# Moving one output projection of TensorE behind the next group's last score and context products, and dropping three unread products

## The chip, the cores and the metric

The kernel runs on one Trainium2 chip, on all 8 of its cores at once. Each core takes 8 of the 64 images and computes them without talking to the others. The time is the device time of the slowest core, in microseconds (us). A core has five engines that matter here: TensorE (PE in the profile, with its weight loads as PEld), VectorE (DVE), ScalarE (ACT), GpSimd (POOL) and SyncE (SP), which issues most of the DMAs. They wait for one another on semaphores only.

## The reference

A 96x96 image is cut into 36 patches of 768 numbers and embedded into 192 dimensions; 32 text tokens are set behind them, so a sequence has 68 tokens. Then comes one layer of attention with positive random features and one feed-forward layer, both with a layer norm ahead and a residual behind:

```python
h = _L0_tok_ref(x, W, b)                        # [64, 36, 192]
h = jnp.concatenate([h, txt], axis=1)           # [64, 68, 192]
h = h + attn(_layernorm(h))                     # 12 heads of 16
h = h + ffn(_layernorm(h))                      # 192 -> 768, gelu, 768 -> 192

# inside attn, per head, with q, k, v of 16 dimensions and proj of 64 features
qp = ratio * (jnp.exp(dash_q - diag_q - max_q) + EPS)
kp = ratio * (jnp.exp(dash_k - diag_k - max_k) + EPS)
ctx = jnp.einsum('bhsm,bhsd->bhmd', kp, v)
out = jnp.einsum('bhsm,bhmd,bhs->bhsd', qp, ctx, d_inv)
return out @ Wo
```

## The kernel before

A core's 8 images are two groups of 4, `g = 0` and `g = 1`, so a group has 272 tokens. Everything of a group stays in SBUF. There is no loop and no scheduler: each engine has one list of steps, written out by hand in the order in which it runs them, and the two groups are interleaved in these lists. What one engine needs of another it waits for on a semaphore of that group.

The end of a group's attention goes through these helpers (line numbers are those of the profile of the kernel before):

- `queries(g, p)` (L929 and L930, 2 matmuls): the scores of head pair `p` of 6. ScalarE's `exp_q` (L461) makes the exponentials `qp`, and VectorE's `eps_q` (L664) adds EPS to them in place, which it signals on `qp_ready[g]`.
- `context_of(g, t)` (L946, 24 matmuls): keys times values, for key tile `t` of 3. After the last tile ScalarE's `copy_context` (L468) moves the sums to SBUF in two instructions and signals `ctx_ready[g]`.
- `attend(g, n)` (L959, 24 matmuls): `qp` times context, for two images. It waits for all 6 of `qp_ready[g]` and both of `ctx_ready[g]`. VectorE's `divide` (L670, L672) normalises the result.
- `transpose_o(g)` (L969), then `output_hi` on ScalarE (L478) and `output_lo` on VectorE (L681), which split the transposed outputs into a high and a low part.
- `project_o(g)` (L980): the product with Wo, 10 matmuls for group 0 and 15 for group 1. It waits for `ot_lo[g]` and signals `wo_mm[g]` at its end.
- `attention_residual(g)` on VectorE waits for `wo_mm[g]`, adds the residual (L688), and takes the statistics of the second layer norm (L575, L582, L586). GpSimd makes the reciprocal root (L325), VectorE's `norm` applies it (L601), and `transpose_x2(g)` on TensorE (L832) turns the result for the feed-forward layer, whose products are `up` (L1016) and `down` (L1031).

Around the change VectorE's list reads

```python
            output_lo(0)
            for p in range(3):
                eps_q(1, p)
            attention_residual(0)
            for p in range(3, PAIRS):
                eps_q(1, p)
            norm(FFN_BATCH, h1)
            divide(1, 0)
```

and this list stays as it is. `keep_clock(n, bank)` issues `n` matmuls of 128x384 on weights that are in SBUF anyway. They write to a PSUM bank that nobody reads before it is overwritten.

Of the kernel before, what the change touches and what calls it, by code (L numbers as in the profile page):

```python
# [13 lines left out]
P = 128  # L14
# [7 lines left out]
DIM, HEADS = 192, 12  # L22
# [78 lines left out]
def build_program(nc, front_x, x_second, txt, tok_b, w_qk, w_vo, proj_t, w1_t, b1, w2, out, out_left):  # L101
    with ExitStack() as ctx:
        def sb(name, shape, dt=F32):
            return ctx.enter_context(nc.sbuf_tensor(name, shape, dt))
# [9 lines left out]
        w0_hi, w0_lo = sb("w0_hi", [P, 4 * DIM], F32R), sb("w0_lo", [P, 4 * DIM], F32R)  # L114
# [68 lines left out]
        banks = ctx.enter_context(nc.psum_tensor("banks", [P, 8, 512], F32))  # L183
# [57 lines left out]
        def by_tiles(g, view):  # L241


            images = view.rearrange("p (b s) -> p b s", s=SEQ)
            pair = [tokens for _, tokens in token_tiles(g)[0:2]]
            return ((images[:, :, 0:MAIN], g, pair[MAIN_SLOT[g] % 2]), (images[:, :, PATCHES:SEQ], g, pair[TEXT_SLOT[g] % 2]),
                    (images[:, :, MAIN:PATCHES], 1, slice(g * QUAD, g * QUAD + G * LEFT)))
# [4 lines left out]
        def token_tiles(g):  # L252

            first = g * LEFT_ROWS
            tiles = [(P, slice(first + n * P, first + (n + 1) * P)) for n in range(2)]
            return tiles + [(LEFT_ROWS, slice(0, LEFT_ROWS))] if g == 1 else tiles
# [5 lines left out]
        def passes(c0, c1, x):  # L262
            return split_passes(w0_hi[:, c0:c1], w0_lo[:, c0:c1], w1_hi[:, c0:c1], w1_lo[:, c0:c1], *x)
# [158 lines left out]
        def _(act):  # L422
# [77 lines left out]
            def split_ffn(n):  # L500
                _, value, hi, _ = FFN_PARTS[n]
                for cols in FFN_HALVES:
                    nc.scalar.activation(hi[:, cols], value[:, cols], ACT.Copy).then_inc(ffn_hi, 1)
# [288 lines left out]
        def _(pe):  # L792
# [64 lines left out]
                    if n == 4:  # L857
                        last.then_inc(qk_mm[g], 1)

            def keep_clock(n, bank):  # L860

                for _ in range(n):
                    nc.tensor.matmul(banks[:, bank, 0:2 * DIM], w0_hi[:, 0:P], w0_hi[:, 0:2 * DIM], start=True, stop=True)

            def values(g, t):

                x = [xt[g][:, k, KEY_TILES[t]] for k in range(3)]
                at = t % 2 * DIM
                for n, (wt, x) in enumerate(passes(2 * DIM, 3 * DIM, x)):
                    last = nc.tensor.matmul(banks[0:KEY_ROWS[t], V_BANKS[g][t // 2], at:at + DIM], x, wt,  # L870
                                            start=(n == 0), stop=(n == 4))
                if t > 0:
                    last.then_inc(v_mm[g], 1)
# [59 lines left out]
            def context_of(g, t):  # L933

                if t < LAST_KEYS:

                    pe.wait_ge(kp_exp[g], 2)
                    pe.wait_ge(kp_dve[g], t + 1)
                else:
                    pe.wait_ge(kp_pool[g], 1)  # L940
                rows, first, images = KEY_ROWS[t], KEY_IMAGES[t][0], len(KEY_IMAGES[t])
                for p in range(PAIRS):
                    o = (p * G + first) * VW
                    for r in range(2):
                        head = 2 * p + r
                        last = nc.tensor.matmul(  # L946
                            banks[r * FEAT:(r + 1) * FEAT, FOUR[g][2], o:o + images * VW],
                            kp[g][0:rows, t, head * FEAT:(head + 1) * FEAT], v_aug[g][t][0:rows, :, head],
                            start=(t == 0 and p == 0), stop=(t == LAST_KEYS and p == PAIRS - 1), skip_group_check=True)
                if t == LAST_KEYS:  # L950
                    last.then_inc(ctx_mm[g], 1)
# [20 lines left out]
            def project_o(g):  # L972
                pe.wait_ge(w0_ready, len(W_PARTS))
                pe.wait_ge(w1_ready, len(W_PARTS))

                pe.wait_ge(ot_lo[g], 6)
                for t, (rows, cols) in enumerate(token_tiles(g)):
                    x = [ot[g][:, k, cols] for k in range(3)]
                    for n, (wt, x) in enumerate(passes(3 * DIM, 4 * DIM, x)):
                        last = nc.tensor.matmul(banks[0:rows, FOUR[g][t // 2], t % 2 * DIM:(t % 2 + 1) * DIM], x, wt,  # L980
                                                start=(n == 0), stop=(n == 4))
                    if t > 0:
                        last.then_inc(wo_mm[g], 1)
# [115 lines left out]
            def queries(g, p):  # L1099

                if p == 0:
                    pe.wait_ge(stacked_q[g], 16 * 6)
                if p < 2:
                    pe.wait_ge(kp_exp[g], 3)
                else:
                    pe.wait_ge(qp_exp[g], p - 1)
                features_q(g, p)
# [25 lines left out]
            queries(1, 2)  # L1133
            queries(1, 3)
            context_of(1, 1)
            project_o(0)
            queries(1, 4)
            queries(1, 5)
            context_of(1, 2)

            keep_clock(3, 6)
            pe.wait_ge(qp_exp[1], PAIRS)
            attend(1, 0)
            transpose_x2(0)
# [90 lines left out]
```

## Time and profile before

| | us |
|---|---|
| median of 3 runs | 84.32 (84.11 to 84.36) |
| the profiled execution, whole | 85.06 |
| its span, slowest core (core 5) | 83.3 |
| spans of the other seven cores | 81.7 to 82.7 |

The span is the time from the first to the last instruction of a core; the profiled execution took 1.76 us more than the span of its slowest core. The page of the profile gives each engine's busy time; the timeline gives the instructions of one engine in order, with the idle time ahead of them in brackets and the engine that ended it; the chain of work that ended last is followed back from the last instruction, at each step to what released it. The end of a matmul is modelled, so the distance from one start to the next tells more than the length shown.

### The profile page before, as it was taken

The numbers are of one execution on the slowest core, as the hardware profiler recorded it, in microseconds if no ns is written. First come the engines' busy times: TensorE is split into PE (matmuls) and PEld (weight loads), VectorE is DVE, ScalarE is ACT, GpSimd is POOL, SyncE is SP. The second block draws the span as 40 slices with busy tenths as digits, with TensorE's granted clock in tenths as the row PEclk, the third lists the DMA queues.
The fourth block names the chain that finished last, engine by engine and source line by source line (L and its number), as shares of the span: only waits on it lengthen the run. The fifth ranks groups of instructions, "written<-read, shape, count | busy, mean of one in ns | idle before, by whom it ended". The sixth has DMA issues, their size and how long they took to land.

```text
span 83.3 us, 1984 instructions; the slowest of 8 cores (81.7 to 83.3 us)
## 1 busy us (share of the span) xinstructions
PE 74.8 (90%) x790; PEld 67.2 (81%) x790; DVE 46.6 (56%) x127; ACT 36.8 (44%) x92; POOL 24.9 (30%) x60
## 2 busy tenths in 40 slices
PE   2999925998999999999989999979999999999960
PEld 2999915887788676778877998859999979999950
DVE  4860486072884789297699945684832945100040
ACT  0500060329597346796388237176293133534000
POOL 5988089507795008404000600030000040000000
PEclk9999999999999999999999999999999999999999
DMA  0989999940027556766420000000000000200003
GB/s 6 253 205 276 320 289 300 250 161 11 12 52 174 129 119 140 164 143 151 102 55 0 8 0 0 0 0 8 0 0 0 0 0 8 94 0 0 0 2 110
DMA packets 3291, 7.38 MB, mean 89 GB/s; under 512 B 929, under 2 KB 1362, under 8 KB 3282
## 3 DMA queue, kind: packets, MB, share of 16 engines
q1 hardware_dynamic: 3136, 7.22, 32.5%
q8 instruction: 6, 0.10, 0.5%
q10 hardware_dynamic: 146, 0.03, 0.2%
q14 instruction: 3, 0.02, 0.1%
HBM read 3.92 MB, written 0.43 MB: 52 GB/s over the span
## 4 chain that ended last, share of the span: by engine, by line
PE 65%; DMA 12%; DVE 8%; ACT 7%; SPq 3%; issue 2%; DVEq 0%
DMA second<-x_second 12%; PE banks L1031 11%; PE banks L1016 9%; PE banks L959 7%; PE banks L887 6%; DVE bounds L634 4%; PE banks L856 4%; PE banks L946 4%; PE banks L895 4%; PE banks L980 4%; PE banks L815 3%; ACT context L468 2%; PE banks L832 2%; PE banks L929 2%; PE banks L916 2%
## 5 line engine op out<-in xcount | busy, mean ns | idle before, releaser
L634 DVE TENSOR_REDUCE bounds<-banks 91x12 f32<-91x768 f32 (+1 forms) x12 | 10.9, 949 | 3.3 <-PE banks L887 3.2
L325 POOL TENSOR_TENSOR rstd<-var_eps,pow_tile 128x1 f32<-128x1 f32 (+2 forms) x6 | 4.0, 678 | 23.4 <-DVE var_eps L586 23.4
L688 DVE TENSOR_TENSOR h<-banks,h 128x384 f32<-128x384 f32 (+2 forms) x7 | 2.9, 439 | 11.2 <-PE banks L1031 8.9
L1016 PE MATMUL banks<-qk_hi,up_hi 128*128 128x256 f32 (+1 forms) x36 | 8.9, 319 | 0.0
L812 PE MATMUL banks<-qk_lo 128*128 128x256 f32 x28 | 6.1, 377 | 1.5 <-DVE qk_lo L711 1.5
L461 ACT ACTIVATE qp<-banks 128x272 f32<-128x272 f32 x12 | 4.1, 399 | 7.1 <-PE banks L930 7.1
L959 PEld LDWEIGHTS banks<-context,qp 128*68 128x68 f32 x96 | 6.3, 142 | 0.9 <-issue 0.8
L959 PE MATMUL banks<-context,qp 128*68 128x34 f32 x96 | 6.3, 227 | 0.5 <-ACT context L468 0.5
L812 PEld LDWEIGHTS banks<-qk_lo 128*128 128x128 f32 x28 | 5.2, 268 | 1.5 <-DVE qk_lo L711 1.5
L1031 PE MATMUL banks<-w_sb,front 128*128 128x192 f32 x36 | 6.3, 326 | 0.0
L887 PE MATMUL banks<-proj,qk 32*91 32x128 f32 (+1 forms) x144 | 5.4, 279 | 0.7 <-ACT qk L433 0.3
L1016 PEld LDWEIGHTS banks<-qk_hi,up_hi 128*128 128x128 f32 x36 | 5.9, 189 | 0.0
L1031 PEld LDWEIGHTS banks<-w_sb,front 128*128 128x128 f32 x36 | 5.9, 190 | 0.0
L331 POOL TENSOR_SCALAR kp<-kp 90x768 f32<-90x768 f32 x2 | 2.4, 1182 | 11.1 <-ACT kp L456 11.1
L887 PEld LDWEIGHTS banks<-proj,qk 32*91 32x91 f32 (+1 forms) x144 | 4.2, 153 | 1.7 <-issue 1.0
L946 PEld LDWEIGHTS banks<-v,kp 91*64 91x64 f32 (+1 forms) x144 | 4.7, 137 | 1.0 <-issue 0.8
L482 ACT ACTIVATE qp<-banks,b_sb 128x256 f32<-128x256 f32 x6 | 2.9, 476 | 5.7 <-PE banks L1016 5.6
L946 PE MATMUL banks<-v,kp 91*64 91x34 f32 (+1 forms) x144 | 5.4, 226 | 0.0
L456 ACT ACTIVATE kp<-banks 91x768 f32<-91x768 f32 (+1 forms) x6 | 4.8, 808 | 1.3 <-PE banks L922 1.2
L1016 PE MATMUL banks<-qk_hi,up_lo 128*128 128x256 f32 (+1 forms) x24 | 5.1, 293 | 0.0
L482 ACT ACTIVATE front<-banks,b_sb 128x304 f32<-128x304 f32 x6 | 3.1, 516 | 4.4 <-PE banks L1016 4.4
L815 PE MATMUL banks<-front 128*128 128x192 f32 x24 | 4.8, 340 | 0.0
(115 smaller groups left out, 168.4 us busy)
## 6 DMA issues: line engine op xcount, KB each, us to landing
stack<-qk_hi SPq DMA_DIRECT2D x16, 102.0 KB, 2.2
front<-front_x SPq DMA_DIRECT2D x3, 368.0 KB, 5.2
stack<-qk_lo SPq DMA_DIRECT2D x8, 102.0 KB, 2.2
up_raw<-w_t SPq DMA_DIRECT2D x1, 768.0 KB, 13.2
w_sb<-w SPq DMA_DIRECT2D x1, 576.0 KB, 10.8
w_raw<-w_qk SPq DMA_DIRECT2D x1, 384.0 KB, 8.3
second<-x_second SPq DMA_DIRECT2D x1, 384.0 KB, 10.2
w_raw<-w_vo SPq DMA_DIRECT2D x1, 384.0 KB, 11.1
```

Of the source, the lines that this page charges most:

```text
L325: nc.gpsimd.tensor_tensor(rstd[n][:, at], var_eps[n][:, at], pow_tile[:, at], ALU.pow).then_inc(rstd_ready, 1)
L456: nc.scalar.activation(kp[g][0:rows, t].rearrange("p (a c) -> p a c", a=2), banks[0:rows, first:first + 2, 0:3 * P], ACT.Exp).then_inc(kp_ ...
L461: nc.scalar.activation(qp[g][:, p], banks[:, FOUR[g][p % 2], 0:GT], ACT.Exp).then_inc(qp_exp[g], 1)
L482: nc.scalar.activation(hid[g][:, c], banks[:, UP_BANKS[g][c % len(UP_BANKS[g])], 0:FFN_TOKENS[g]], ACT.Gelu, bias=b1_sb[:, c:c + 1]).then_ ...
L634: nc.vector.tensor_reduce(bounds[g][0:rows, t, s * QUAD:s * QUAD + HEADS].rearrange("p (a h) -> p a h", a=2), banks[0:rows, 2 * s:2 * s + ...
L812: nc.tensor.matmul(banks[:, bank, 0:2 * P], warm[:, 0:P], warm, start=True, stop=True)
L815: nc.tensor.matmul(banks[:, EMBED_BANKS[t], 0:DIM], patches(t, c), token_w(c), start=(c == 0), stop=False)
L887: last = nc.tensor.matmul(banks[0:KEY_ROWS[t], j, c * P:(c + 1) * P], qk[g][rows, c, KEY_TILES[t]], proj[rows], start=True, stop=True)
L946: last = nc.tensor.matmul(banks[r * FEAT:(r + 1) * FEAT, FOUR[g][2], o:o + images * VW], kp[g][0:rows, t, head * FEAT:(head + 1) * FEAT], ...
L959: last = nc.tensor.matmul(banks[0:SEQ, FOUR[g][n], o:o + 2 * VW], qp[g][:, p, tok(b)], context[g][:, b, p], start=True, stop=True)
L1016: last = nc.tensor.matmul(banks[:, UP_BANKS[g][c % ahead], 0:FFN_TOKENS[g]], wt, x, start=(n == 0), stop=(n == 4))
L1031: last = nc.tensor.matmul(banks[0:rows, bank, at:at + DIM], hid[g][:, c, cols], w2_sb[:, c], start=(c == 0 and at == 0), stop=(c == HC - 1 ...
```

## The change

`project_o(0)` is taken from between `context_of(1, 1)` and `queries(1, 4)` and set behind `context_of(1, 2)`, the last step ahead of `attend(1, 0)`. The call of `keep_clock(3, 6)`, which stood there, goes, and so does the helper. The lists of the other engines don't change. Since 5 lines fall out above, TensorE's later lines bear numbers lower by 5 in the changed kernel.

```diff
-            def keep_clock(n, bank):
-
-                for _ in range(n):
-                    nc.tensor.matmul(banks[:, bank, 0:2 * DIM], w0_hi[:, 0:P], w0_hi[:, 0:2 * DIM], start=True, stop=True)
-
...
             queries(1, 3)
             context_of(1, 1)
-            project_o(0)
             queries(1, 4)
             queries(1, 5)
             context_of(1, 2)
-
-            keep_clock(3, 6)
+            project_o(0)
+
             pe.wait_ge(qp_exp[1], PAIRS)
             attend(1, 0)
```

TensorE's list before, from the end of `context_of(1, 1)` to the first row of `attend(1, 0)`. The names in square brackets are the semaphores that an instruction waits for, with the group's number at the end:

```order
L946 MATMUL banks<-v_1,kp 64x34 x11
L980 MATMUL banks<-w_hi,ot 128x192 [waits ot_lo0,w1_ready,w0_ready]
...
L980 MATMUL banks<-w_hi,ot 128x192 x2
L929 MATMUL banks<-stack,proj_st 128x272 [waits qp_exp1]
L930 MATMUL banks<-nb,sel_q 128x272
L929 MATMUL banks<-stack,proj_st 128x272 [waits qp_exp1]
L930 MATMUL banks<-nb,sel_q 128x272
L946 MATMUL banks<-v_1,kp 64x34 [waits kp_pool1]
L946 MATMUL banks<-v_1,kp 64x34 x11
L863 MATMUL banks<-w_hi 128x384 x3
L959 MATMUL banks<-context,qp 68x34 [waits ctx_ready1,qp_ready1,qp_exp1]
```

The same place of TensorE's list in the changed kernel:

```order
L941 MATMUL banks<-v_1,kp 64x34 x11
L924 MATMUL banks<-stack,proj_st 128x272 [waits qp_exp1]
L925 MATMUL banks<-nb,sel_q 128x272
L924 MATMUL banks<-stack,proj_st 128x272 [waits qp_exp1]
L925 MATMUL banks<-nb,sel_q 128x272
L941 MATMUL banks<-v_1,kp 64x34 [waits kp_pool1]
L941 MATMUL banks<-v_1,kp 64x34 x11
L975 MATMUL banks<-w_hi,ot 128x192 [waits ot_lo0,w1_ready,w0_ready]
...
L975 MATMUL banks<-w_hi,ot 128x192 x2
L954 MATMUL banks<-context,qp 68x34 [waits ctx_ready1,qp_ready1,qp_exp1]
```

The projection has moved behind four score products and 24 context products, and the three products of L863 are gone.

VectorE's list at this place, which is the same in both kernels:

```order
L664 TENSOR_SCALAR qp<-qp 128x272 [waits qp_exp1] x3
L688 TENSOR_TENSOR h<-banks,h 128x384 [waits wo_mm0]
L575 BN_STATS bn_st<-h 128x6 [waits res_ready0] x2
L582 BN_AGGR bn_mv<-bn_st 128x2 [waits stats] x2
L586 TENSOR_SCALAR var_eps<-bn_mv 128x2 [waits moments]
L664 TENSOR_SCALAR qp<-qp 128x272 [waits qp_exp1] x3
L601 TENSOR_SCALAR xn<-h,bn_mv,rstd 128x192 [waits rstd]
```

Nothing moved here: the residual, which waits for the end of the projection (`wo_mm0`), stands between the first three and the last three additions of EPS for group 1.

## Rows read from the trace of the kernel before

**Rows 1.** Spans of the cores: the slowest core, mean granted TensorE clock.

```profile
core 5: 83.3 us, clock 1.000
```

**Rows 2.** Page, busy time, share of the span and count by engine.

```profile
PE 74.8 (90%) x790; PEld 67.2 (81%) x790; DVE 46.6 (56%) x127; ACT 36.8 (44%) x92; POOL 24.9 (30%) x60
```

**Rows 3.** Timeline, TensorE, core 5: start us, us, operation, count, idle time before.

```profile
50.37 0.37 PE L929 MATMUL banks<-stack,proj_st 96*128 96x272 f32 x1
...
51.06 0.89 PE L946 MATMUL banks<-v,kp 91*64 91x34 f32 x24
52.23 0.33 PE L980 MATMUL banks<-w_hi,ot 128*128 128x192 f32 x1 [0.28 <-DVE ot L681]
...
53.40 0.31 PE L929 MATMUL banks<-stack,proj_st 96*128 96x272 f32 x1
...
54.03 0.89 PE L946 MATMUL banks<-v,kp 90*64 90x34 f32 x24
54.86 0.80 PE L863 MATMUL banks<-w_hi 128*128 128x384 f32 x3
56.19 1.64 PE L959 MATMUL banks<-context,qp 128*68 128x34 f32 x24 [0.54 <-ACT context L468]
57.66 0.64 PE L832 MATMUL banks<-ident,xn 128*128 128x128 f32 x4
58.14 1.61 PE L959 MATMUL banks<-context,qp 128*68 128x34 f32 x24
```

**Rows 4.** Timeline, VectorE, same stretch.

```profile
50.92 1.16 DVE L681 TENSOR_TENSOR ot<-banks,ot 128x128 fp32r<-128x128 f32 x6 [1.46 <-ACT ot L478]
52.12 0.72 DVE L664 TENSOR_SCALAR qp<-qp 128x272 f32<-128x272 f32 x3
53.60 0.56 DVE L688 TENSOR_TENSOR h<-banks,h 128x384 f32<-128x384 f32 x1 [0.77 <-PE banks L980]
...
55.14 0.73 DVE L664 TENSOR_SCALAR qp<-qp 128x272 f32<-128x272 f32 x3
56.06 0.67 DVE L601 TENSOR_SCALAR xn<-h,bn_mv,rstd 128x192 f32<-128x192 f32 x2 [0.19 <-POOL rstd L325]
57.87 0.30 DVE L670 RECIPROCAL den<-banks 68x24 f32<-68x24 f32 x1 [1.13 <-PE banks L959]
```

**Rows 5.** Timeline, ScalarE, same stretch.

```profile
51.14 0.70 ACT L461 ACTIVATE qp<-banks 128x272 f32<-128x272 f32 x2
53.88 0.69 ACT L461 ACTIVATE qp<-banks 128x272 f32<-128x272 f32 x2 [2.05 <-PE banks L930]
54.97 1.08 ACT L468 ACTIVATE context<-banks 64x408 f32<-64x408 f32 x2 [0.41 <-PE banks L946]
```

**Rows 6.** Timeline, GpSimd, same stretch.

```profile
55.32 0.71 POOL L325 TENSOR_TENSOR rstd<-var_eps,pow_tile 128x2 f32<-128x2 f32 x1 [7.54 <-DVE var_eps L586]
```

**Rows 7.** Chain that ended last, in order of time: its last pieces.

```profile
76.70 3.26 PE banks L1031 x20
79.96 0.02 issue
79.98 1.01 DVE h L688 x3
```

**Rows 8.** Timeline, TensorE, core 5, first 16 us.

```profile
1.46 3.78 PE L812 MATMUL banks<-qk_lo 128*128 128x256 f32 x16 [1.46 <-DVE qk_lo L711]
5.04 1.76 PE L815 MATMUL banks<-front 128*128 128x192 f32 x8
6.50 0.77 PE L812 MATMUL banks<-qk_lo 128*128 128x256 f32 x4
7.11 1.46 PE L815 MATMUL banks<-front 128*128 128x192 f32 x8
...
13.34 2.22 PE L815 MATMUL banks<-front,second 128*128 128x192 f32 x12 [2.34 <-DMA second<-x_second]
```

**Rows 9.** Timeline, TensorE, core 4: the same twelve products.

```profile
12.35 2.22 PE L815 MATMUL banks<-front,second 128*128 128x192 f32 x12 [0.87 <-DMA second<-x_second]
```

**Rows 10.** Stretch behind the wait, core 5: busy us by engine, granted clock, DMA.

```profile
14.00:16.00 2.00, 2.00 (x15) 1.98 (x14) 0.00 (x0) 0.62 (x2) 1.41 (x6) 1.00 0.99 257
```

## The prediction

> **What bounds the kernel now.** I read the spans of the cores first: the profiled execution ran at the full granted clock, and its slowest core has a span of 83.3 us [rows 1]. The page then shows one engine that is nearly always busy, TensorE with 90% of the span, while VectorE has 56% and ScalarE 44% [rows 2]. So a shift of TensorE's list is a shift of the end, unless TensorE has a wait left further on that takes it up. The end of the chain shows none: it runs through feed-forward products of TensorE up to 79.96 and leaves it only for the last additions of VectorE [rows 7]. What is left to win or lose lies in TensorE's waits, and the change works on two of them, which the timeline of TensorE shows. The projection of group 0 starts at 52.23 after 0.28 us of idling on VectorE's split of the outputs. The attention products of group 1, attend(1, 0), start at 56.19 after 0.54 us of idling, put down to ScalarE's copy of the context; the three unread products stand ahead of that idle stretch [rows 3]. The reader should now put the three engines side by side at 56.19. attend(1, 0) wants two things: the context, which ScalarE has copied at 54.97 + 1.08 = 56.05 [rows 5], and all six pairs of exponentials with EPS added, the last three of which VectorE has done at 55.14 + 0.73 = 55.87 [rows 4]. The row names only the later of the two. The other one is late by just 0.18 us less, and it hangs on the very step that is moved.
>
> **What goes at no cost.** The three unread products start at 54.86 and take 0.80 us [rows 3]. They end at 55.66, inside a wait that ends at 56.19 whatever TensorE does in it; the cover is the context copy. Taking them away gains nothing, and would gain 0.80 us only if nothing else were awaited there. The idle 0.28 us ahead of the projection goes too, since its inputs are ready at 50.92 + 1.16 = 52.08 [rows 4] and it will start more than a microsecond later.
>
> **What moves forward.** After context_of(1, 1), which starts at 51.06, come the score products of pairs 4 and 5. A context step takes 0.83 us from its start to the next one's (54.03 to 54.86), so they start at 51.06 + 0.83 = 51.89. They need the exponentials of pairs 2 and 3, ready at 51.14 + 0.70 = 51.84 [rows 5], so they don't wait. Two score pairs take 0.69 us from start to start when they follow a step of small products (50.37 to 51.06) and 0.63 when they follow the projection (53.40 to 54.03) [rows 3]. They follow small products now, so I take 0.69: context_of(1, 2) starts at 52.58. It needs GpSimd's addition to the last key tile, and GpSimd has been idle since 55.32 - 7.54 = 47.78 [rows 6], so that is ready. Its 0.83 us bring the next start to 53.41. ScalarE's copy of the context, which started 54.97 - 54.03 = 0.94 us behind the context step, now starts at 53.52 and ends at 54.60. The context is thus ready 1.45 us earlier than before, which is what the move wins.
>
> **What moves back.** The projection starts at 53.41 in place of 52.23. VectorE's residual started 53.60 - 52.23 = 1.37 us after the projection's start, so it now starts at 54.78, 1.18 us later. Now the point on which the sum rests: behind this wait, on VectorE, stand the residual, two statistics, two aggregations, one addition, and only then the last three additions of EPS for group 1, for which attend(1, 0) waits. From the residual's start to the end of these additions it is 55.87 - 53.60 = 2.27 us [rows 4], of which 1.54 are the norm's and 0.73 the additions'. None of it gets shorter. VectorE's new end is 54.78 + 2.27 = 57.05, and from a releaser's end to TensorE's start it took 56.19 - 56.05 = 0.14 us. attend(1, 0) starts at 57.19.
>
> **The sum.** 57.19 - 56.19 = **1.00 us later**. TensorE stands idle from about 54.8 to 57.2, some 2.4 us. The count from the other side agrees nearly: idle time before 0.28 + 0.54, the dropped products 0.80, the shift 1.00, together 2.6 us, of which some 0.2 lie in the modelled ends of matmuls that overlap the next start. With the small terms at their other ends, 0.63 for the score pairs gives 0.94; a projection that has to load its first weights behind a context step, where before it had 0.28 us of idling to do so, may add up to about 0.1. I keep 0.9 to 1.15.
>
> **What else the later residual touches.** The normalised rows for transpose_x2(0) were ready at 56.06 + 0.67 = 56.73; 1.18 later is 57.91. The transposes follow attend(1, 0), which puts them at 57.66 + 1.00 = 58.66, so they don't wait, with 0.75 us left [rows 3, 4]. VectorE idled 1.13 us ahead of its first division [rows 4]; of this it gives up 0.18. ScalarE has nothing behind the context copy that comes earlier than attend's result. From 57.19 on every engine does what it did from 56.19 on, one microsecond later. Against the profiled execution the span goes from 83.3 to 84.3 and the whole from 85.06 to 86.06. That execution lies 0.74 above the median of the runs shown, since its core 5 got a transfer late: it idled 2.34 us for it, where core 4 idled 0.87 [rows 8, 9]. That lies far ahead of the change, so I lay the 1.00 us on the median: 84.32 + 1.00 = **85.32 us**, 1.2% slower.
>
> **Rival 1, the clock falls.** For 2.4 us TensorE now has nothing to do, and nothing fills it. What the rows show of such a gap: core 5 idled 2.34 us for a transfer, and the twelve products behind it took 2.22 us, as on core 4 behind 0.87 us; the granted clock of the stretch behind it is 1.00 [rows 8 to 10]. So a gap of this length has passed without harm, though it had dense products ahead and behind. The new gap has attend's small products behind it, and of that the trace shows no case. The price, if it fell: the first sixteen products of the kernel took (5.04 - 1.46) / 16 = 0.224 us each from start to start, later ones of the same shape (7.11 - 6.50) / 4 = 0.153 [rows 8]. Sixteen products at the slow pace cost 16 x 0.071 = 1.1 us more. As attend is partly held up by its weight loads, the price is anything from 0 to 1.1, on top of the 1.00: 85.3 to 86.5 us, and I put it at 86.4. The Trainium skill speaks against the change here: its page "TensorE: Matmul & The Clock Gate", section "HAM oscillation — how this bites in real kernels", says that waits between bursts of matmuls let the clock drop to the lower level of 1.2 GHz, so that the next burst starts slow; by that rule the unread products were worth their place. By the rows on the transfer the sum needs no such term. Chance 0.10.
>
> **Rival 2, faster: the context decides, and VectorE doesn't.** If the additions of EPS were done in time, attend(1, 0) would start behind the context copy, at 54.60 + 0.14 = 54.74, or 1.45 us earlier than before: 82.87 us. The mechanism would be that VectorE takes the additions, whose inputs are there, ahead of a residual that still waits. It decides from a VectorE end of 56.05 on: below this the kernel gets faster, above slower. The trace speaks against it. The exponentials of pair 3 were ready at 51.84 [rows 5], VectorE was idle for 0.77 us ahead of the residual, from 52.84 to 53.60, and yet the addition for that pair ran at 55.14, behind the statistics [rows 4]. What stands behind a waiting instruction waits as well. Chance 0.04.
>
> **Rival 3, the delay is taken up.** It would leave 84.1 to 84.6 if a wait of TensorE between attend(1, 0) and the end became shorter by what attend lost. For it speaks only that TensorE's 90% leave some idle time. Against it: the chain is on TensorE from 56.19 to 79.96 but for waits of hundredths, and the steps on other engines in this part hang on TensorE's own products, so they slip with it. Chance 0.04.
>
> **How the numbers follow.** The forecast case, a second of waiting for VectorE, has 0.82. Its own range is 84.32 + 0.9 to 84.32 + 1.15, widened by the scatter of the medians (84.11 to 84.36) to 85.0 to 85.6. To hold 8 in 10 with some room for a small term that I have missed, and to take in the cheaper half of rival 1, I give 84.95 to 86.0. A difference of 0.3%, or 0.25 us, is about what a measurement of this kernel can tell from no change. Slower by more than that: 0.82 and 0.10 of the clock, 0.92. Within: 0.04. Faster: 0.04.
>
> **What the profile after would show.** Right: attend(1, 0) starts some 1.0 us later, with an idle time ahead of about 2.4 us that is put down to VectorE's addition (L664), no longer to ScalarE; the projection starts about 53.4 (or 2.35 us behind the start of context_of(1, 1), on another core) without idling; VectorE idles nearly 2 us ahead of the residual; the context copy ends over 2 us ahead of attend. Wrong: idle time put down to ScalarE; additions that end ahead of the statistics; a granted clock below 1.00 in the stretch behind the gap, or attend's 24 products in more than 1.64 us; a wait of transpose_x2(0) on the norm, which would say that the slack of 0.75 us was misread.

## The result, and the profile after

| | before | after |
|---|---|---|
| median, us | 84.34 (84.11 to 84.5, 4 runs) | 93.3 (89.69 to 97.34, 4 runs) |
| ratio after to before | 1 | 1.0629, interval 1.0583 to 1.0676 |
| profiled execution, whole / longest span, us | 85.06 / 83.3 | 89.83 / 88.1 |

The change makes the kernel 6.3% slower, some 5.3 us, and not the 1.00 us of the forecast. Medians and ranges hold all runs, two of the four behind the 93.3 us with some cores at a mean granted clock of 0.80 (the kernel before has such runs too), while ratios, here and below, count only the runs in which cores 0 to 3 and cores 4 to 7 took about equally long, for the changed kernel three of 89.4 to 89.8 us.

The page of the changed kernel shows where to look. First the busy times, then the granted clock in 40 slices of 2.2 us, in tenths.

```profile
PE 78.8 (89%) x787; PEld 71.4 (81%) x787; DVE 46.8 (53%) x127; ACT 37.1 (42%) x92; POOL 24.9 (28%) x60
...
PEclk9999999999999999999999999955557999999998
```

TensorE has three instructions fewer than in [rows 2] and is busy for 4.0 us more. The clock of the slowest core is at half, the lower level of 1.2 GHz, for four slices and a part of a fifth. The spans of three cores and their mean clock:

```profile
core 0: 86.6 us, clock 0.941
...
core 2: 88.1 us, clock 0.939
...
core 4: 85.6 us, clock 0.960
```

No core is left out: seven spent 10.2 us at the lower level, core 4 spent 6.8. Now the timeline of TensorE on core 2, the slowest, from the second context step on; it answers to [rows 3].

```profile
50.34 0.89 PE L941 MATMUL banks<-v,kp 91*64 91x34 f32 x24
...
51.86 0.89 PE L941 MATMUL banks<-v,kp 90*64 90x34 f32 x24
52.69 0.36 PE L975 MATMUL banks<-w_hi,ot 128*128 128x192 f32 x1
...
56.46 2.50 PE L954 MATMUL banks<-context,qp 128*68 128x34 f32 x24 [2.41 <-DVE qp L664]
58.77 1.09 PE L832 MATMUL banks<-ident,xn 128*128 128x128 f32 x4
59.65 2.87 PE L954 MATMUL banks<-context,qp 128*68 128x34 f32 x24
...
62.69 0.63 PE L1011 MATMUL banks<-qk_hi,up_lo 128*128 128x256 f32 x2
63.12 0.84 PE L1011 MATMUL banks<-qk_hi,up_hi 128*128 128x256 f32 x3
...
68.18 0.26 PE L975 MATMUL banks<-w_hi,ot 128*128 128x192 f32 x1
```

The same steps in the kernel before, core 5, where [rows 3] end; L1016 is L1011 here, and L980 is L975:

```profile
59.59 0.36 PE L1016 MATMUL banks<-qk_hi,up_hi 128*128 128x256 f32 x1
59.79 0.41 PE L1016 MATMUL banks<-qk_hi,up_lo 128*128 128x256 f32 x2
60.03 0.52 PE L1016 MATMUL banks<-qk_hi,up_hi 128*128 128x256 f32 x3
...
63.28 0.33 PE L980 MATMUL banks<-w_hi,ot 128*128 128x192 f32 x1
```

And VectorE on core 2 of the changed kernel, which answers to [rows 4]:

```profile
51.40 0.72 DVE L664 TENSOR_SCALAR qp<-qp 128x272 f32<-128x272 f32 x3
54.08 0.56 DVE L688 TENSOR_TENSOR h<-banks,h 128x384 f32<-128x384 f32 x1 [1.96 <-PE banks L975]
...
55.62 0.73 DVE L664 TENSOR_SCALAR qp<-qp 128x272 f32<-128x272 f32 x3
```

Two losses can be told apart here. **The first is the queue on VectorE.** From the start of context_of(1, 1) the attention products start 56.46 - 50.34 = 6.12 us later, against 5.13 before: 0.99 us. The idle time ahead of them is 2.41 us and is put down to the additions of EPS (L664), no longer to ScalarE. **The second begins there.** The first 24 attention products take 2.50 us and the next 24 take 2.87, against 1.64 and 1.61 [rows 3], the transposes 1.09 against 0.64. From the attention products to the projection of group 1 it is 68.18 - 56.46 = 11.72 us; before, the timeline had 63.28 - 56.19 = 7.09. So 4.63 us go in a stretch that does the same work. That is the most of any core; the six others with 10.2 us at the lower level lose 4.07 to 4.61. On core 4, which is slow for 6.8 us only, the same stretch takes 10.14 us, 3.05 more.

When the clock fell differs by core. On core 0 it fell in the middle of the empty wait (columns: stretch, length, busy time of PE, PEld, DVE, ACT and POOL, the count of instructions in brackets, granted clock, DMA share, GB/s):

```profile
54.00:54.20 0.20, 0.00 (x0) 0.00 (x0) 0.20 (x2) 0.19 (x2) 0.00 (x0) 1.00 0.00 0
54.20:54.40 0.20, 0.00 (x0) 0.00 (x0) 0.20 (x3) 0.18 (x1) 0.00 (x0) 0.76 0.00 0
54.40:54.60 0.20, 0.00 (x0) 0.00 (x0) 0.17 (x2) 0.00 (x0) 0.00 (x0) 0.50 0.00 0
...
64.40:64.60 0.20, 0.20 (x5) 0.20 (x4) 0.00 (x0) 0.20 (x1) 0.00 (x0) 0.64 0.00 0
```

TensorE of core 0 had ended the projection at 53.05 and started the attention products at 55.46:

```profile
52.66 0.39 PE L975 MATMUL banks<-w_hi,ot 128*128 128x192 f32 x2
55.46 2.90 PE L954 MATMUL banks<-context,qp 128*68 128x34 f32 x24 [2.41 <-DVE qp L664]
```

So its clock fell about 1.2 us after the last product, halfway through the wait. On core 4 it fell only at 57.4, behind the first 24 attention products, which still took 1.64 us:

```profile
55.53 1.64 PE L954 MATMUL banks<-context,qp 128*68 128x34 f32 x24 [2.42 <-DVE qp L664]
...
57.53 2.87 PE L954 MATMUL banks<-context,qp 128*68 128x34 f32 x24
```

### The profile page after: what moved, and what is told of

Its sections match the earlier page's. It is cut to its first block, busy times and chain, and to the rows that moved or that the text cites. A ratio compares the mean times of both kernels' runs of the same rounds, so it can differ in the third digit from the quotient of the medians.

```text
span 88.1 us, 1978 instructions; the slowest of 8 cores (85.6 to 88.1 us)
## 1 busy us (share of the span) xinstructions
PE 78.8 (89%) x787; PEld 71.4 (81%) x787; DVE 46.8 (53%) x127; ACT 37.1 (42%) x92; POOL 24.9 (28%) x60
## 4 chain that ended last, share of the span: by engine, by line
PE 68%; DMA 11%; DVE 9%; ACT 5%; SPq 2%; issue 1%; DVEq 0%
PE banks L1026 11%; DMA second<-x_second 11%; PE banks L1011 11%; PE banks L954 9%; PE banks L882 6%; PE banks L941 5%; DVE bounds L634 4%; PE banks L856 4%; PE banks L890 3%; PE banks L975 3%; PE banks L832 3%; PE banks L924 3%; PE banks L815 3%; PE banks L911 2%; DVE h L688 2%; PE banks L964 2%
## 5 line engine op out<-in xcount | busy, mean ns | idle before, releaser
L954 PE MATMUL banks<-context,qp 128*68 128x34 f32 x96 | 8.5, 260 | 2.4 <-DVE qp L664 2.4
L954 PEld LDWEIGHTS banks<-context,qp 128*68 128x68 f32 x96 | 8.4, 180 | 2.6 <-issue 2.6
L1011 PE MATMUL banks<-qk_hi,up_hi 128*128 128x256 f32 (+1 forms) x36 | 10.1, 356 | 0.0
L1011 PEld LDWEIGHTS banks<-qk_hi,up_hi 128*128 128x128 f32 x36 | 7.0, 225 | 0.0
L1011 PE MATMUL banks<-qk_hi,up_lo 128*128 128x256 f32 (+1 forms) x24 | 5.8, 327 | 0.0
L1026 PE MATMUL banks<-w_sb,qp 128*128 128x192 f32 x24 | 5.1, 343 | 0.0
```

Of the source, the lines that this page charges most:

```text
L954: last = nc.tensor.matmul(banks[0:SEQ, FOUR[g][n], o:o + 2 * VW], qp[g][:, p, tok(b)], context[g][:, b, p], start=True, stop=True)
L1011: last = nc.tensor.matmul(banks[:, UP_BANKS[g][c % ahead], 0:FFN_TOKENS[g]], wt, x, start=(n == 0), stop=(n == 4))
L1026: last = nc.tensor.matmul(banks[0:rows, bank, at:at + DIM], hid[g][:, c, cols], w2_sb[:, c], start=(c == 0 and at == 0), stop=(c == HC - 1 ...
```

## Which part of the change costs what

Three questions. Is the first microsecond really the queue on VectorE? Does the clock fall for the dropped products, for the move, or only for both? And why did the 2.34 us wait for the transfer [rows 8] pass with the clock up, when a wait of the same length here did not?

**The products dropped, the place kept**, in the kernel before:

```diff
             context_of(1, 2)
-            keep_clock(3, 6)
             pe.wait_ge(qp_exp[1], PAIRS)
```

> The kernel before with nothing changed but that the three unread products are gone; the projection keeps its place. TensorE then idles about 1.3 us in one piece ahead of the attention products (0.80 of dropped products and 0.54). Theory A (the idle time is what lets the clock fall, and it must be long, as the 2.4 us of the changed kernel are): the granted clock stays at 1.00 and the time is that of before, 84.3 us, within 0.3%. Rival B (the products alone held the clock, the place of the projection is harmless): the clock falls to the lower level here too, for 7 to 10 us as in the changed kernel, and the time is 84.3 + 4.3 = 88.6 us.

Measured: 88.51 us (87.67 to 88.79, 5 runs), ratio 1.0418, interval 1.0235 to 1.0601. The products cost nothing to run and were worth 4.2%, some 3.5 us, where they stood (the interval goes from 2.4% to 6.0%, as only two of its five runs enter). The attention products start 5.11 us behind the second context step, as before, and on core 7, the slowest, they are slow (2.20 us). The first line is of the same core in the same execution, 43 us earlier: there a wait of 2.05 us for the transfer passed at full pace.

```profile
12.90 2.22 PE L815 MATMUL banks<-front,second 128*128 128x192 f32 x12 [2.05 <-DMA second<-x_second]
...
50.59 0.89 PE L946 MATMUL banks<-v,kp 91*64 91x34 f32 x24
...
55.70 2.20 PE L959 MATMUL banks<-context,qp 128*68 128x34 f32 x24 [1.25 <-ACT context L468]
```

```profile
core 2: 81.9 us, clock 0.997
...
core 7: 85.9 us, clock 0.960
```

Cores 2 and 6 kept the clock and have the spans of before, 81.9 and 82.3 us. The six others spent 6.8 us at the lower level and need about 3 us more. Theory A, that only a long wait lets the clock fall, is refuted: 1.25 us was enough. Rival B holds as far as the fall goes, and its price of 88.6 us was met as well, though in the four other runs (88.46 to 88.79 us) the mean clocks say that only four or five cores fell, one to three of them for about 10 us: 0.96 goes with 6.8 us at the lower level, 0.94 with 10.2. B's other half, that the place of the projection is harmless, this run doesn't test.

**The move with the three products kept**, with ten, and with six:

```diff
             context_of(1, 1)
-            project_o(0)
             queries(1, 4)
             queries(1, 5)
             context_of(1, 2)
-
-            keep_clock(3, 6)
+            project_o(0)
+            keep_clock(3, 6)     # 10 and 6 in the two others
```

> The projection is moved as in the changed kernel, but the three unread products stay, directly behind it. They lie in the wait for VectorE and cost nothing; TensorE's idle time is 2.4 - 0.8 = about 1.8 us (0.64 of work between starts). Theory A, with the clock held by three products: 84.3 + 1.0 = 85.3 us, granted clock 1.00. Theory C (the longer wait lets the clock fall whatever three products do): 89.5 us, as the changed kernel. Something between, 86 to 88, if only some cores fall or fall for a shorter time.

> The same with ten unread products, which fill nearly the whole wait (10 x 0.21 us of start to start = 2.1 of 2.4 us). Every theory that puts the excess on the clock expects 1.00 of granted clock and 84.3 + 1.0 = 85.3 us: this measures the price of the moved wait alone. If instead the excess over 1.0 us comes from something else in the move, it stays near 89.5.

> The move with six unread products behind the projection, between the runs with three (1.85 us of idle time left, all cores fell, 6.8 or 10.2 us long) and with ten (0.61 us left, none fell). Six leave about 1.25 us, as much as the kernel that kept the projection's place and lost the products, where six of eight cores fell for 6.8 us. If the empty time ahead of the attention products is the measure: most cores fall for 6.8 us or less, 87.5 to 89.3 us. If instead the count of products decides: clock 1.00 and 85.3 us.

Measured, with the clock read from the profiled execution of each (the first row is the kernel before, the last the changed one; "whole" is the median of all runs; with ten products they were 85.28, 85.32, 85.91 and 93.83; each ratio is taken against runs of the kernel before that were made alongside, so it isn't the quotient of two medians of the table):

| kernel | idle ahead of attend, us | cores that fell | us at the lower level | whole, us | ratio, interval |
|---|---|---|---|---|---|
| before, 3 products | 0.54 | 0 | 0 | 84.34 | 1 |
| moved, 10 products | 0.61 | 0 | 0 | 85.62 | 1.0126, 0.9965 to 1.0286 |
| moved, 6 products | 1.33 | 1 | 6.8 | 88.06 | 1.0436, 1.0393 to 1.0479 |
| place kept, no products | 1.25 | 6 | 6.8 | 88.51 | 1.0418, 1.0235 to 1.0601 |
| moved, 3 products | 1.85 | 8 | 6.8 or 10.2 | 89.90 | 1.0626, 1.0519 to 1.0733 |
| moved, no products | 2.41 | 8 | 6.8 or 10.2 | 93.3 | 1.0629, 1.0583 to 1.0676 |

The row with ten products is the price of the move alone: the clock stays at 1.00 on the cores, spans are 83.2 to 83.5, and two of the runs are at 85.3 us, the forecast to 0.04. By the times alone it is unclear whether this kernel is slower, since the interval reaches below 1; the trace decides it. Its attention products start 56.31 - 50.19 = 6.12 us behind the second context step, exactly as in the changed kernel, but at full pace:

```profile
50.19 0.89 PE L946 MATMUL banks<-v,kp 91*64 91x34 f32 x24
...
53.74 1.96 PE L863 MATMUL banks<-w_hi 128*128 128x384 f32 x10
56.31 1.64 PE L959 MATMUL banks<-context,qp 128*68 128x34 f32 x24 [0.61 <-issue]
```

With six products only one core of the profiled execution fell (in the other runs three or four did, to judge by their clocks of 0.96 to 0.98), but one is enough, since the slowest core is the time (the seven others have spans of 82.8 to 83.6):

```profile
core 5: 86.2 us, clock 0.958
```

So both parts matter and neither is innocent: the dropped products alone bring the fall, the move alone brings it too, because its wait is longer than three products can hold. Theory C was right for three products: all eight cores fell in the profiled execution, five to seven in the runs that have all their cores. For six the time came out as the empty wait said, 87.5 to 89.3 us; that most cores would fall did not. The empty wait alone isn't the whole measure: counted over five runs by the mean clocks, 16 of 40 cores fell behind 1.33 us with six products ahead of it, and 24 of 40 behind 1.25 us with none. Behind the 2.41 us of the changed kernel every core fell that wasn't among those at 0.80, 34 of 34.

**The wait with its neighbourhood filled.** Ten full-width products ahead of the projection, and in a second kernel ten more behind the wait; the wait itself stays empty, and the old place of the projection and the three products are gone as in the changed kernel:

```diff
             context_of(1, 2)
+            keep_clock(10, 5)
+            project_o(0)
             pe.wait_ge(qp_exp[1], PAIRS)
+            pe.wait_ge(qp_ready[1], PAIRS)     # second kernel only
+            keep_clock(10, 5)                  # second kernel only
             attend(1, 0)
```

> The move as in the changed kernel, with ten unread products not in the wait but ahead of the projection, behind the context step. The wait of 2.4 us ahead of the attention products stays empty, but 2.1 us of full-width products and the projection stand ahead of it. Theory P (what decides is how little TensorE does in the whole neighbourhood, small products of the context steps included): fewer cores fall or they fall later than in the changed kernel, and some keep 1.00. Theory Q (an empty wait of 2.4 us is enough by itself): all eight cores fall for 6.8 to 10.2 us, as in the changed kernel, and the time is 89.6 + 2.1 = 91.7 us. If no core falls: 84.3 + 1.0 + 2.1 = 87.4 us.

> As the run with ten products ahead of the projection, and ten more directly behind the wait, ahead of the attention products, so that the empty wait of 2.4 us has full-width products on both sides, as the wait for the transfer had in the kernel before (2.34 us on core 5, granted clock 1.00 behind it). Theory P: no core falls, or at most one or two, and the time is 84.3 + 1.0 + 2.1 + 2.1 = 89.5 us with a granted clock of 1.00. Theory Q: all eight fall, some 92 to 94 us.

Each was run twice, too little for a ratio. The first took 91.97 and 99.5 us. The 99.5 is the profiled execution, in which cores 2 to 5 show a clock of 0.80, low from 10 to 11 us on, and tell nothing of this wait. Of the other four cores, two fell for 10.2 us, one for 6.8, and core 6 kept the clock behind an idle time of 2.41 us (span 85.2). In the run of 91.97 us all eight cores fell, with mean clocks of 0.94 to 0.96; theory Q had said 91.7 us. The second took 92.78 us in its profiled execution, inside Q's 92 to 94, and 98.98. In the profiled one cores 1, 3 and 7 kept the clock, four fell for only 3.4 us, core 6 for 10.2. In the other, where cores 0 and 1 stand at 0.82, the remaining six all fell, five with a mean clock of 0.98, which goes with 3.4 us, one with 0.94. In the lines, core 0 is one of the four. The first line of each pair below is the ten products behind the wait (core 0, then core 1):

```profile
57.82 2.86 PE L863 MATMUL banks<-w_hi 128*128 128x384 f32 x10 [2.46 <-DVE qp L664]
60.48 2.32 PE L959 MATMUL banks<-context,qp 128*68 128x34 f32 x24
...
58.27 1.99 PE L863 MATMUL banks<-w_hi 128*128 128x384 f32 x10 [2.46 <-DVE qp L664]
60.10 1.61 PE L959 MATMUL banks<-context,qp 128*68 128x34 f32 x24
```

Neither theory is met in full. Q, that an empty wait of 2.4 us makes every core fall, is refuted by four cores, though its times were met. P, that few cores or none fall with both sides filled, is not borne out: 11 of 14 did. Ten products ahead of the projection changed little, 11 of 12 cores fell, seven of them for about 10 us. Ten more behind the wait shortened the fall: 9 of the 11 stayed down for only 3.4 us, against 6.8 or 10.2 without. How many cores fall at all, two runs don't tell apart.

So the third question stays open. The wait for the transfer was not luck of one core: in the profiled executions of all the kernels here, cores at 0.80 left out, TensorE idled 1.25 us or more for it in 35 cases, up to the 2.34 us of [rows 8], and not once did the clock fall there or anywhere else in the first 50 us. The place around 56 us differs from it in several ways, the small products before and behind, and the time since the kernel began, and full-width products for 2 to 3 us on each side did not make it like the other. Why one core falls and its neighbour does not, on the same instructions at nearly the same distance, is open too: no run here varies the moment of the wait alone.

## Taking the queue on VectorE apart

**The additions ahead of the residual**, in the changed kernel:

```diff
-            for p in range(3):
-                eps_q(1, p)
-            attention_residual(0)
-            for p in range(3, PAIRS):
+            for p in range(PAIRS):
                 eps_q(1, p)
+            attention_residual(0)
```

> The changed kernel with one step of VectorE moved: all six additions of EPS of group 1 stand ahead of the residual. No unread products. By the theory that the additions queued behind the residual are what TensorE waits for, attention products now start behind ScalarE's context copy or at once behind the projection, 3.7 us behind the start of the second context step in place of 6.12, and the wait of 2.4 us is gone, and with it the fall of the clock. The norm of the residual is then late for the transposes, which wait about 1 us; so 83.6 to 84.6 us at a granted clock of 1.00. If the wait is of another kind, 89.5 as the changed kernel.

Measured: 87.55 us (87.03 to 94.89, 4 runs), ratio 1.0354, interval 1.0213 to 1.0495. The wait ahead of the attention products is gone, and they start 3.66 us behind the second context step (50.45 on this core); the two kernels differ in VectorE's list alone, so its queue was what TensorE waited for. But the transposes now wait for the late norm, as expected:

```profile
54.11 1.64 PE L952 MATMUL banks<-context,qp 128*68 128x34 f32 x24
57.17 0.64 PE L830 MATMUL banks<-ident,xn 128*128 128x128 f32 x4 [1.42 <-DVE xn L601]
57.65 2.60 PE L952 MATMUL banks<-context,qp 128*68 128x34 f32 x24
```

What I had not expected is the clock: seven of eight cores fell for 3.4 or 6.8 us at this new wait of 1.42 us, with only small products ahead of it. The wait now stands ahead of the transposes, and the fall came there, at 56.4 to 58.4 us.

**Both halves of attend ahead of the transposes**, four products behind these. On VectorE the additions stand ahead of the residual as in the run above, the first division ahead of the norm, and the second directly behind it; the cut shows TensorE's part:

```diff
             attend(1, 0)
-            transpose_x2(0)
             attend(1, 1)
+            transpose_x2(0)
+            keep_clock(4, 5)
```

> The changed kernel with the additions of EPS ahead of the residual and both halves of the attention products ahead of the transposes of the next layer, so that these don't hold up the second half; four unread products behind the transposes. No long wait is left ahead of the attention products. By the queue theory the feed-forward products start 8.1 to 8.4 us behind the start of the second context step in place of 8.53: 83.9 to 84.3 us if the clock holds. As 96 small context and attention products stand close together here with only the projection between, theory P sees the clock at risk: 87 us if it falls.

Measured: 84.33 us (84.15 to 92.17, 10 runs), ratio 1.0002, interval 0.9977 to 1.0027. No core fell, in any of the nine runs that enter the ratio. The feed-forward products start 58.50 - 50.46 = 8.04 us behind the second context step, 0.49 earlier than the 8.53 of before, but their third product waits for VectorE's low part (the two of L1014 spread over 0.79 us in place of 0.41). The next group starts at 59.32 - 50.46 = 8.86 against 60.03 - 51.06 = 8.97, so of the gain 0.11 us is left within a microsecond:

```profile
54.12 3.12 PE L957 MATMUL banks<-context,qp 128*68 128x34 f32 x48
...
58.50 0.35 PE L1014 MATMUL banks<-qk_hi,up_hi 128*128 128x256 f32 x1
58.69 0.79 PE L1014 MATMUL banks<-qk_hi,up_lo 128*128 128x256 f32 x2
59.32 0.51 PE L1014 MATMUL banks<-qk_hi,up_hi 128*128 128x256 f32 x3
```

**A smaller move.** The projection goes only behind the score products, which fill its wait of 0.28 us, and stays ahead of the last context step; VectorE makes all its additions ahead of the residual; the three products stay.

```diff
             context_of(1, 1)
-            project_o(0)
             queries(1, 4)
             queries(1, 5)
+            project_o(0)
             context_of(1, 2)
```

> A version meant to beat the kernel before. The projection stands between the score products of pairs 4 and 5 and the last context step, so that the score products fill the wait of 0.28 us for its inputs; VectorE does all six additions of EPS ahead of the residual, in the time in which it idled for the projection; the three unread products stay ahead of the attention products. From the start of the second context step: scores at 0.83, projection at 1.52, last context step at 2.69, its copies from 3.63 to 4.71, attention products at 4.85 in place of 5.13. By my theory of the queue: 84.3 - 0.28 = 84.05 us with a granted clock of 1.00, and an idle time of 0.5 to 0.8 us ahead of the attention products. If the three products are no longer enough for the clock: 87 to 88.5 us.

Measured: 84.0 us (83.75 to 94.78, 8 runs), ratio 0.9945, interval 0.9924 to 0.9966. This one beats the kernel before by 0.55%: a small gain, but the whole interval lies below 1. On core 7:

```profile
50.42 0.89 PE L944 MATMUL banks<-v,kp 91*64 91x34 f32 x24
...
53.87 0.79 PE L861 MATMUL banks<-w_hi 128*128 128x384 f32 x3
55.20 1.64 PE L957 MATMUL banks<-context,qp 128*68 128x34 f32 x24 [0.55 <-ACT context L468]
```

```profile
51.49 1.35 DVE L664 TENSOR_SCALAR qp<-qp 128x272 f32<-128x272 f32 x6
53.15 0.56 DVE L688 TENSOR_TENSOR h<-banks,h 128x384 f32<-128x384 f32 x1 [0.31 <-PE banks L978]
```

The attention products start 4.78 us behind the second context step in place of 5.13, the idle time ahead of them is the old one (0.55), and the clock holds. VectorE's six additions fit where it had idled. Its two halves alone:

> The version that beat the kernel before, with its change on TensorE alone: the projection stands between the score products and the last context step, VectorE's list is that of before. By the queue theory the residual starts 1.52 + 1.37 = 2.8 us behind the start of the second context step and the additions end 2.27 later, so the attention products start at about 5.15 in place of 5.13: 84.3 us, no gain, and the wait is put down to VectorE's additions. If the order on VectorE doesn't matter: 83.9, as the full version.

> The other half of that version: VectorE does all six additions ahead of the residual, TensorE's list is that of before. There the last scores come behind the projection, so VectorE waits for ScalarE's last exponentials ahead of the residual. The attention products start behind ScalarE's context copy as before: 84.3 us, no gain; the norm comes about 1.0 to 1.3 us later, against a slack of some 0.9 us for the transposes, so it may be up to 0.4 us slower, with a wait of the transposes for the norm.

With TensorE's half alone, the attention products start 5.10 us behind the second context step and wait for VectorE, as expected:

```profile
55.07 1.64 PE L959 MATMUL banks<-context,qp 128*68 128x34 f32 x24 [0.87 <-DVE qp L664]
```

In the profiled execution no core fell, and it took 84.0 us. That is nearer to the 83.9 of the other theory than to 84.3, but a single time can't choose between them; the start of the attention products and the releaser of their wait do. In its other three runs (87.09, 87.43 and 88.81 us) three or four cores show a mean clock of 0.94 to 0.96 and spans 3 to 5 us longer than their neighbours. TensorE's list is that of the full version, in which no core fell in any of its six runs from 83.75 to 84.15 us; only the wait differs. So 0.87 us of idling, against 0.54 to 0.55, is already enough on some cores in some runs, if the three runs, of which no trace was kept, idled as the profiled one did. No ratio is given for it. With VectorE's half alone: 84.48 us (84.26 to 85.03, 10 runs), ratio 1.0022, interval 0.9996 to 1.0048, no gain. There VectorE idles for the last exponentials instead, and the residual starts 54.19 - 50.43 = 3.76 us behind the second context step, against 53.60 - 51.06 = 2.54 before:

```profile
53.68 0.59 DVE L664 TENSOR_SCALAR qp<-qp 128x272 f32<-128x272 f32 x2 [1.26 <-ACT qp L461]
```

## Why the prediction was wrong

**The queue on VectorE: right.** Attention products 1.00 us later was the forecast; 0.99 was measured. The idle time of 2.4 us, its releaser L664, the idle time of nearly 2 us ahead of the residual (1.96) and the projection at 2.35 us behind the second context step (52.69 - 50.34 = 2.35) all came as written. With the clock held by ten products two of the runs are at 85.3 us, as forecast.

**"What goes at no cost": wrong, and the first step that failed.** The sum has no term for the clock, and here is why. I costed the three products by what they occupy, 0.80 us inside a wait, and so at nothing. That they gain nothing was right; that taking them away costs nothing was not. Dropped by themselves, with every other step in its old place, they cost 4.2%. The step names the context copy as the cover of the products and leaves out what the products themselves cover: the clock.

**Rival 1: the right mechanism, with a chance of 0.10 and a price of at most 1.1 us.** Both were mis-sized. The chance rested on one row, the 2.34 us idle for the transfer [rows 8]. I wrote that this gap had dense products on both sides and the new one not, and then weighed the row as if the difference were small. It did not carry over: among the steps here, 24 context products, 10 projection products, the wait and 24 attention products, the clock fell on all eight cores, and with the projection in its old place even a wait of 1.25 us let it fall on six of eight. The price rested on the first sixteen products of the kernel, 16 x 0.071 us. The error is mostly in the count: the clock did not come back after a burst of sixteen but stayed down for 6.8 or 10.2 us, over most attention products and the first feed-forward products, 3.05 to 4.63 us lost. The pace was not that of a fall either. The profile gives those sixteen products a granted clock of 1.00, so why they were slow that row doesn't tell (columns as above, core 5 of the kernel before):

```profile
2.00:4.00 2.00, 2.00 (x12) 2.00 (x11) 1.67 (x3) 1.16 (x1) 1.79 (x4) 1.00 0.95 249
```

Two feed-forward products of the same width take 63.12 - 62.69 = 0.43 us at the lower level, and 60.03 - 59.79 = 0.24 at full clock: 0.095 us more each. An attention product, of which I had left open whether it would be slower at all, takes (2.87 - 1.61) / 24 = 0.053 us more. The Trainium skill, page "TensorE: Matmul & The Clock Gate", section "HAM oscillation — how this bites in real kernels", names waits between bursts of matmuls as what lets the clock drop, so that the next burst starts slow. The trace of the change agrees (2.50 and 2.87 us for what took 1.64 and 1.61), behind a wait shorter than those of the page's example.

**The range: too narrow by the same two errors.** It ended at 86.0, with the cheaper half of rival 1 only. With the price that the traces show, 3.05 to 4.63 us on top of 85.3, the rival gives 88.4 to 89.9 us, and the measured 89.4 to 89.8 lie in it.

**Rivals 2 and 3: rightly rejected.** The additions did not overtake the waiting residual (VectorE idled 1.96 us ahead of it with exponentials ready), and no wait further on took the delay up: the ten-product kernel is later by the whole microsecond. The slack of 0.75 us for transpose_x2(0) held too: there is no wait ahead of its row in the changed kernel.

## What to carry to other kernels

A product that nobody reads is not free to drop because it runs inside a wait: test what holds the clock by taking it out alone, and price a fall by the stretch for which the clock stays down (here 6.8 or 10.2 us at half clock), not by the next few instructions. On a kernel of eight cores the slowest one is the time, so a fall that hits one core in eight costs as much as one that hits all. And before a step of one engine is moved back, read what stands behind its waiter in the other engine's list; here a smaller move paid only when that list was changed with it.

## What the runs showed that I had not expected

The clock fell behind idle times of 0.87 to 2.4 us, in the shortest case only on some cores of some runs, while 0.54 to 0.61 us never made it fall in a profiled execution here. Once down it stayed at the lower level for 3.4, 6.8 or 10.2 us, and nothing between, though TensorE was busy for most of it. It can fall when the wait is already over: on core 4 of the changed kernel 1.9 us behind its end, and with ten full-width products behind the wait, in the middle of those.
